# A four-tap convolution in a delta-rule kernel: the oldest tap of nine of ten head pairs goes from VectorE to ScalarE and GpSimd

## The edit

ScalarE, after it has written the newest tap of a head, writes the oldest one scaled by its weight to a new buffer `oldest` (two, by the parity of the pair). VectorE does the correction and two taps. GpSimd adds `oldest` to `cv` when VectorE has finished the pair, and silu waits for that as well. Pair 3, the last of the keys, stays as it was. On GpSimd the gathers of expert rows are given out two at a time between the additions, and the power (`key_powers`) comes after the addition of pair 5. The matrix `W` now shares the space of `lanes`, which makes room.

```diff
+        SPLIT = (0, 1, 2, 4, 5, 6, 7, 8, 9)
...
+            def first_taps(m, j, h):
+                last = A(conv(j)[:, h, :], pair_bank(m, j)[:, h, :], ACT.Copy, scale=cw[:, 2 * j + h, TAPS - 1:TAPS])
+                if j in SPLIT:
+                    last = A(by_lane(oldest[:, j % 2, h, :])[:, :, TAPS - 1:LT], by_lane(pair_bank(m, j)[:, h, :])[:, :, 0:LT - TAPS + 1],
+                             ACT.Copy, scale=cw[:, 2 * j + h, 0:1])
+                last.then_inc(s["tap3_done"], 1)
...
             def silu(m, par, j):
...
                 wait(act, "taps_done", PAIRS * m + j + 1)
+                if j in SPLIT:
+                    wait(act, "oldest_added", splits(m, j) + 1)
...
+            def last_tap(j):
+                return TAPS - 2 if j in SPLIT else TAPS - 1
...
-                for d in range(1, TAPS):
+                for d in range(1, last_tap(j) + 1):
...
+            def add_oldest(m, j):
+                wait(G, "tap3_done", 2 * (PAIRS * m + j) + 2)
+                wait(G, "taps_done", PAIRS * m + j + 1)
+                late = pair_by_lane(conv(j))[:, :, :, TAPS - 1:LT]
+                G.tensor_tensor(late, late, pair_by_lane(oldest[:, j % 2])[:, :, :, TAPS - 1:LT], op=ALU.add).then_inc(s["oldest_added"], 1)
...
             def after_keys(f, par, more):
+                rows = gather(f)
+                add_oldest(f, 4)
                 if more:
                     key_halo(f + 1)
+                next(rows)
+                add_oldest(f, 5)
                 key_powers(f)
-                gather(f)
+                for j in range(6, 10):
+                    next(rows)
+                    add_oldest(f, j)
+                for _ in rows:
+                    pass
...
             def scan(m, par, f, last):
...
                     squares(m, c)
...
+                    if more and c in SPLIT:
+                        add_oldest(f, c)
                     if c < 3:
                         read(m, par, c + 1, 1)
                     factor(m, c)
```

More of the change, by code:

```diff
@@ L774, in attention @@
         xt = sb("xt", [P, DC, GT])
-        kT = sb("kT", [P, 2, H, GT]); qT = sb("qT", [P, H, GT]); vc = sb("vc", [P, VC, GT]); cv = sb("cv", [P, 2, 2, GT]); sq = sb("sq", [P, 2, GT])
+        kT = sb("kT", [P, 2, H, GT]); qT = sb("qT", [P, H, GT]); vc = sb("vc", [P, VC, GT]); cv = sb("cv", [P, 2, 2, GT]); oldest = sb("oldest", [P, 2, 2, GT]); sq = sb("sq", [P, 2, GT])
         tails = sb("tails", [P, QKV, LANES, 3]); corr = sb("corr", [P, QKV, LANES, 3]); ctmp = sb("ctmp", [P, QKV, LANES, 2])
@@ L786, in attention @@
         ks = sb("ks", [P, HV])[:, :]; osq = ks
-        R = sb("R", [P, HV]); W = sb("W", [P, H, 2, DV]); in_pair = sb("in_pair", [P, 2])
+        R = sb("R", [P, HV]); W = lanes[:, :, :].rearrange("p i j -> p (i j)").rearrange("p (h k v) -> p h k v", h=H, k=2); in_pair = sb("in_pair", [P, 2])
         t2 = sb("t2", [P, HV]); O = sb("O", [P, HV]); O3 = sb("O3", [P, HV])
@@ L805, in attention @@
             "gpsimd": "wt_done sidx_done k_halo_step k_halo vq_halo_step vq_halo qg_ready knorm_done "
-                      "sd_half sd_done osq_done f_step f_done",
+                      "sd_half sd_done osq_done f_step f_done oldest_added",
         }
@@ L834, in attention, with splits @@
         TAP_OPS = 2 * TAPS - 1
+        SPLIT = (0, 1, 2, 4, 5, 6, 7, 8, 9)
+        def splits(m, j):
+            return len(SPLIT) * m + SPLIT.index(j)
         def conv_dst(j, par):
@@ L1269, in tap3 @@
                 for h in range(2):
-                    last = A(conv(j)[:, h, :], pair_bank(m, j)[:, h, :], ACT.Copy, scale=cw[:, 2 * j + h, TAPS - 1:TAPS])
-                last.then_inc(s["tap3_done"], 2)
+                    first_taps(m, j, h)
             def tap3_head(m, j, h):
@@ L1281, in tap3_head @@
                     tail.then_inc(s["tails_done"], 1)
-                A(conv(j)[:, h, :], pair_bank(m, j)[:, h, :], ACT.Copy, scale=cw[:, 2 * j + h, TAPS - 1:TAPS]).then_inc(s["tap3_done"], 1)
+                first_taps(m, j, h)
             def silu(m, par, j):
@@ L1462, in tap @@
                                               in1=late, op0=ALU.mult, op1=ALU.add)
-                last.then_inc(s["taps_done" if h == 1 and d == TAPS - 1 else "tap"], 1)
+                last.then_inc(s["taps_done" if h == 1 and d == last_tap(j) else "tap"], 1)
             def taps(m, par, j):
@@ L1469, in taps @@
                 wait(dve, "k_halo" if j < KP else "vq_halo", m + 1)
-                head_correction(m, j, 0, 2, 2)
+                begun = TAP_OPS + 1 - 2 * last_tap(j)
+                head_correction(m, j, 0, 2, begun)
                 yield
-                for d in range(1, TAPS):
+                for d in range(1, last_tap(j) + 1):
                     for h in range(2):
-                        wait(dve, "tap", i + 2 if d == 1 else i + 2 + 2 * (d - 2) + h + 1)
+                        wait(dve, "tap", i + begun if d == 1 else i + begun + 2 * (d - 2) + h + 1)
                         tap(m, j, h, d)
@@ L1482, in head_taps @@
                 wait(dve, "k_halo", m + 1)
-                head_correction(m, j, h, h + 1, 1)
+                begun = TAPS - last_tap(j)
+                head_correction(m, j, h, h + 1, begun)
                 yield
-                for d in range(1, TAPS):
-                    wait(dve, "tap", i + d)
+                for d in range(1, last_tap(j) + 1):
+                    wait(dve, "tap", i + begun + d - 1)
                     tap(m, j, h, d)
@@ L1772, in gather @@
                 apart(G)
+                yield
                 for c in range(GROUP):
+                    yield
                     for k in range(2):
@@ L1814, in after_keys @@
             def after_keys(f, par, more):
+                rows = gather(f)
+                add_oldest(f, 4)
                 if more:
                     key_halo(f + 1)
+                next(rows)
+                add_oldest(f, 5)
                 key_powers(f)
-                gather(f)
+                for j in range(6, 10):
[3 more added lines that the diff above has]
+                    pass
             def first():
                 decay_sums(0, 0, 0)
+                add_oldest(0, 0)
                 decay_sums(0, 0, 1)
+                add_oldest(0, 1)
+                add_oldest(0, 2)
                 read(0, 0, 0, 0)
```

## The computation

```python
def short_conv(x, w):                      # 4 taps, causal, per channel
    Kc = w.shape[-1]
    xp = jnp.pad(x, ((0, 0), (Kc - 1, 0), (0, 0))).transpose(0, 2, 1)
    y = lax.conv_general_dilated(xp, w[:, None, :], (1,), 'VALID', feature_group_count=w.shape[0])
    return jax.nn.silu(y.transpose(0, 2, 1))
...
q = short_conv(x @ Wq, conv_q); k = short_conv(x @ Wk, conv_k); v = short_conv(x @ Wv, conv_v)
...
def step(S, inp):                          # per token, q and k normalised
    q_t, k_t, v_t, g_t, b_t = inp
    S = S * jnp.exp(g_t)[..., None, None]
    u = (v_t - jnp.einsum('bhk,bhkv->bhv', k_t, S)) * b_t[..., None]
    S = S + jnp.einsum('bhk,bhv->bhkv', k_t, u)
    o_t = jnp.einsum('bhk,bhkv->bhv', q_t, S)
    return (S, o_t)
```

## Baseline

| what | value |
|---|---|
| profiled execution, its time | 2698.07 us |
| its span in the trace | 2696.3 us |
| mean granted TensorE clock | 0.972 of full speed |
| TensorE busy in the span | 2209.9 us (82%) |
| VectorE busy | 1897.0 us (70%) |
| ScalarE busy | 1301.1 us (48%) |
| GpSimd busy | 1137.6 us (42%) |
| 1510 to 1620 us, about one group: TensorE, VectorE, ScalarE, GpSimd busy | 97.93, 101.57, 67.80, 47.18 us |

### Profiler output for the unedited kernel

One profiled execution on the slowest core, in us unless ns is written; L12 is line 12 of the kernel. 1 busy time (PEld: TensorE's weight loads), 2 busy tenths in 40 slices (PEclk: granted clock), 3 DMA queues, 4 the chain that ended last, 5 costly groups with the idle time before them and its releaser, 6 DMA issues. The chain is left out here.

```text
span 2696.3 us, 93822 instructions
## 1 busy us (share of the span) xinstructions
PE 2209.9 (82%) x36541; PEld 1556.1 (58%) x36542; DVE 1897.0 (70%) x3913; ACT 1301.1 (48%) x3667; POOL 1137.6 (42%) x1146
## 2 busy tenths in 40 slices
PE   3443269999999688889888898898888988889887
PEld 3333259999999345655555555555554555545546
DVE  4333522222223598999988999989988998989985
ACT  0000024444434366665665666656655566565662
POOL 3434624444444334436335253362442624526333
PEclk9999979999999899999999999999999999999998
DMA  4322532222222010010010100101001001010000
GB/s 141 120 92 100 194 124 72 72 72 72 72 70 70 24 31 21 25 43 22 24 32 14 43 22 25 43 17 30 22 24 43 21 26 29 18 43 22 24 23 21
DMA packets 105643, 135.04 MB, mean 50 GB/s; under 512 B 39360, under 2 KB 78816, under 8 KB 105056
## 3 DMA queue, kind: packets, MB, share of 16 engines
q0 software_dynamic: 23552, 61.38, 7.3%
q1 hardware_dynamic: 62448, 40.55, 5.6%
q10 hardware_dynamic: 19312, 28.33, 3.0%
HBM read 76.18 MB, written 54.00 MB: 48 GB/s over the span
## 5 line engine op out<-in xcount | busy, mean ns | idle before, releaser
L1461 DVE SCALAR_TENSOR_TENSOR att_cv<-att_psA,att_cw,att_cv 128x508 f32<-128x508 f32 (+2 forms) x660 | 479.3, 738 | 7.6
L999 PE MATMUL att_psA<-att_xt,att_wqkv 128*128 128x512 f32 x880 | 432.2, 624 | 17.0 <-DMA att_xt<-xn_cols 12.6
L1795 POOL TENSOR_TENSOR att_Sd<-att_S,att_mst 128x1024 f32<-128x1024 f32 x128 | 242.8, 1902 | 464.3 <-DVE att_S L1575 441.1
L734 PE MATMUL moe_psHT<-moe_xT,moe_w1s 128*128 128x128 f32 x2176 | 268.7, 277 | 0.0
L999 PEld LDWEIGHTS att_psA<-att_xt,att_wqkv 128*128 128x128 f32 x880 | 157.3, 194 | 185.2 <-issue 162.4
L744 PE MATMUL moe_psY<-moe_w,moe_hT 128*128 x1088 | 257.9, 380 | 0.0
L734 PEld LDWEIGHTS moe_psHT<-moe_xT,moe_w1s 128*128 128x128 f32 x2176 | 257.1, 194 | 0.2
L675 ACT ACTIVATE moe_hT<-moe_psHT,moe_b1T 128x128 f32<-128x128 f32 x544 | 155.1, 368 | 202.3 <-PE moe_psHT L734 202.3
L701 DVE TENSOR_TENSOR moe_y<-moe_psY,moe_b2b 128x256 f32<-128x256 f32 x136 | 57.8, 425 | 271.5 <-PE moe_psY L744 161.3
L1461 DVE SCALAR_TENSOR_TENSOR att_cv<-att_psC,att_cw,att_cv 128x508 f32<-128x508 f32 (+2 forms) x300 | 214.5, 736 | 0.6
L744 PEld LDWEIGHTS moe_psY<-moe_w,moe_hT 128*128 128x128 f32 x1088 | 197.0, 191 | 21.3
(11 more groups left out here) (247 smaller groups left out, 4419.3 us busy)
## 6 DMA issues: line engine op xcount, KB each, us to landing
expert_out<-moe_y POOLq DMA_DIRECT2D x136, 128.0 KB
route_x_in<-in_L_attn_x_dram SPq DMA_DIRECT2D x64, 128.0 KB, 3.9
xn_rows<-route_xn ACTq DMA_DIRECT2D x16, 512.0 KB, 3.8
xn_cols<-route_xnT ACTq DMA_DIRECT2D x16, 512.0 KB, 3.1
moe_w<-in_L_ffn_W_dram ACTq DMA_DIRECT2D x2, 4096.0 KB, 30.1
att_xt<-xn_cols SPq DMA_DIRECT2D x16, 512.0 KB, 4.2
att_xr<-in_L_attn_x_dram SPq DMA_DIRECT2D x64, 128.0 KB, 2.7
out_dram<-att_xr SPq DMA_DIRECT2D x256, 32.0 KB
```

The lines of the kernel that those rows point to most:

```text
L734: last = nc.tensor.matmul(psHT[par][:, c * P:(c + 1) * P], w1s[:, par, d, c * P:(c + 1) * P], xT[:, par, d], start=(d == 0), stop=(d == DC ...
L999: last = MM(pair_bank(m, j)[:, h, :], wqkv[:, c, (2 * j + h) * P:(2 * j + h + 1) * P], xt[:, c, :], start=(c == 0), stop=(c == DC - 1))
L1461: last = V.scalar_tensor_tensor(out=late, in0=by_lane(pair_bank(m, j)[:, h, :])[:, :, 0:LT - d], scalar=cw[:, 2 * j + h, TAPS - 1 - d:TAPS ...
L1795: G.tensor_tensor(new, old, bc(mst[:, par, c, 4:4 + LANES, hs], 3, DV), op=ALU.mult).then_inc(s["sd_done" if two else "sd_half"], 1)
```

## Timing with the edit

New time over old: 1.0816, so slower.

The kernel became slower: 2919.36 us, the median of ten executions (2911.99 to 2934.78), against 2700.04 us before, a ratio of 1.0816 with a 95% interval of 1.0794 to 1.0838. That is 219 us, or 13.7 us in each of the 16 groups, where the prediction had 11 us in all.

A forecast was written before the change was run, and what follows sets the result against it. VectorE was taken to bound the attention: 13.2 us a group saved, but the inversion 4 to 5 us longer and the scan keeping 3 to 4 us, net about 0.7 us a group worse, 11 in all: 2711 us, range 2620 to 2780.

The forecast's parts named there:

- VectorE bounds the kernel in the attention, 13.2 us a group are to be had: Attention: VectorE, busy 101.57 of 110 us a group, sets the pace; 18 taps of 0.733 us fewer save 13.2 us.
- pair 9's correction: Timeline before: copy ended at 1512.49, correction began at 1512.58, read as no slack in the loop to speak of.
- The copies: ScalarE: 18 scaled copies a group of 0.63 us each, counted as 1.26 us more in a pair's loop.
- The loop: Inversion: taps, addition, silu, first taps take 5.8 us against VectorE's 4.5; VectorE idles 1 to 2 us in six pairs.
- The power: GpSimd in the inversion: pair 6 sits behind the power of 5.44 us, so VectorE idles some 4 us more.
- The links left over: End of the inversion: with 12 fewer taps, 8 more links of about 0.4 us run after the last pair, 3 us.
- GpSimd in the way of VectorE: Inversion: GpSimd delays VectorE's links; one took 1.11 us beside a GpSimd product, not about 0.4; no total given.
- The scan: Pairs 0 to 2, in the scan, should keep 3 to 4 of their 4.4 us gain.
- a gain of 211 us: VectorE in the attention: 13.2 us a group saved by fewer taps, over 16 groups, if nothing else ended later.

## Review

### Why the prediction was wrong, point by point

**The main cause.** The time taken off VectorE was worth nothing in this order of instructions, so all that was put in its place was loss. With the oldest tap left out of the result, 18 taps of 0.733 us a group fewer on VectorE and nothing in their place, the kernel took 2704.4 us, against 2702.1 us before. With ScalarE's scaled copies added it took 2805.1 us (101 us more), and with GpSimd's additions and the wait for them 2919.4 us (114 us more).

**"VectorE bounds the kernel in the attention, 13.2 us a group are to be had"** is the step that failed, and the range fell with it. It was read from a busy share: 101.57 of 110 us. That share said how much work VectorE had, not what it waited for. In the stretch of the inversion TensorE is nearly as busy, as the windows of one inversion and the scan after it show in the kernel before (start:end, length, busy us of TensorE, its weight loads, VectorE, ScalarE, GpSimd with instruction counts, then the granted clock, the DMA share and GB/s):

```profile
1474.85:1535.38 60.53, 52.35 (x729) 29.50 (x729) 53.78 (x122) 35.10 (x96) 19.77 (x19) 0.94 0.15 44
1535.38:1584.76 49.38, 46.24 (x1299) 31.68 (x1298) 46.19 (x75) 31.90 (x88) 27.38 (x24) 1.00 0.03 8
```

The pairs come to VectorE when TensorE has projected them and ScalarE has written the first taps, and with fewer taps they came at the same times: ScalarE began on pair 9 35.3 us after the inversion's start, against 35.5. VectorE, which takes its program in order, then stood 9.2 us in each inversion, instead of 2.3, before its corrections (its first operation on each pair), with links (the small operations of the inversion's chain) behind them that it couldn't run. A kernel that puts more links ahead of each correction wasn't tried, so it stays open what the removal is worth in another order. The Trainium skill, in "Perfetto Trace Analysis", section "Identifying the Most-Contended Engine", has the engine with the highest occupancy optimized first, and judges TensorE's headroom by other measures than its matmul busy share. Here VectorE was busy longest in the inversion (53.78 us, TensorE 52.35) and its relief gave nothing, so for this kernel the measurement decides against that order of work.

The forecast also took pair 9's correction, which began right after the first taps, as the sign of a loop through silu without slack. In that inversion of the kernel before, ScalarE had done the silu that the loop waits for at 1510.48 and then stood 0.66 us until TensorE had projected pair 9:

```profile
1509.22 1.26 ACT L1294 ACTIVATE att_qT<-att_cv 128x512 f32<-128x512 f32 x2
1511.14 0.19 ACT L1268 ACTIVATE att_tails<-att_psA 128x24 f32<-128x24 f32 x1 [0.66 <-PE att_psA L999]
```

**The copies** were counted as 1.26 us in the loop of a pair, and not for the work that ScalarE hands on later. They were nearly half of the loss. The 48% for ScalarE over the whole span hid the second half of the inversion, where it works almost without a gap and hands over to TensorE (the squares from which TensorE sums the query norms) and to VectorE (the first taps). In the kernel before, the room for the copies of pairs 8 and 9 was

```profile
1503.65:1526.25 22.60, 17.93 (x198) 10.42 (x196) 21.98 (x48) 20.04 (x63) 1.07 (x1) 1.00 0.10 30
```

with ScalarE busy 20.04 of 22.60 us. The change also raises the count that VectorE waits for only after the copies, which VectorE doesn't read: with the copies and no additions its correction began 2.6 us after ScalarE started on a pair, where it was 1.4 us without copies in pairs 6 to 9. With the copies alone the inversion grew by 4.84 us and the scan by 1.19 us against the kernel without the tap: 16 x 4.84 + 15 x 1.19 = 95 of the 101 us. Putting TensorE's projection of pair 9 ahead of the norms that wait for ScalarE gave 22 us of them back (2782.8 us), and nothing where there were no copies (2705.9 us). Between those two kernels 77 us remain, and how they divide among the things that ScalarE hands over is open.

**The loop** (taps, addition, silu, first taps of the next pair but one) of 5.8 us against 4.5 us of VectorE's work, with an idle time of 1 to 2 us in each of six pairs, looked confirmed: VectorE idled 10.9 us an inversion before the corrections with the change. But it idled 9.2 us without any copy or addition. Most of that idle time only shows that the work had gone, not who took the time. **The power** on GpSimd, said to hold up pair 6 by some 4 us, did come first (in one inversion the addition of pair 6 began as the power ended). But VectorE waited only 1.6 us before pair 6; its longest wait was before pair 9, 5.1 us on average, and that was 5.2 us with the copies alone, without additions. So no run shows the 4 us.

**The links left over** after the last pair, put at 3 us, were about 4 us: from the last tap of pair 9 to the inversion's end it is 17.3 us before and 21.6 us with the tap dropped. That step held in kind.

**GpSimd in the way of VectorE** was named but not sized. With the change the second operation of each step of the inversion's chain, an addition, takes 14.4 us an inversion instead of 10.1, the corrections 2.7 instead of 1.1, and the residuals of the scan (a subtraction on VectorE) 5.2 instead of 2.2: 8.9 us a group. The Trainium skill, in "SBUF — State Buffer", section "SBUF: two separate sides", says that a VectorE operation with two SBUF inputs and a GpSimd operation that reads SBUF exclude each other for the whole instruction; the trace agrees: a link normally of 0.31 us took 2.31 us beside an addition and ended 0.17 us after it. It agrees on reading as well: with GpSimd writing zeros instead, these additions of the chain were at 328 ns on average, against 336 before and 479 with the change.

**The scan** was to keep 3 to 4 of the 4.4 us that its pairs 0 to 2 save. It gave 1.7 us with the tap dropped (50.29 to 48.57), and lost 4.3 us with the change. In the scan the addition stands in GpSimd's order ahead of the multiplication of the state, pushes that onto the residual, which is on the path to the next chunk's solve, and holds silu and so the next first taps. With GpSimd writing zeros and silu waiting the scan was 54.02 us, with GpSimd adding constants and silu not waiting 54.80 us, against 49.76 us with the copies alone. What the two share is the place in GpSimd's order; a kernel with that place and neither wait nor reads wasn't run, so this reading is argued. In the whole kernel the first cost 80 us over the copies alone and the second 64 us, and both together, in the change, only 114 us, which fits a part that they share.

The direction was the forecast's, at 0.48 slower against 0.40 faster, but not for its reasons; the size was off by a factor of 20, as a gain of 211 us stood in its sum that did not exist. Without that gain the sum would give 222 us, close to the measured 219 by luck: it holds a wait behind the power that no run shows, and only 1.26 us in the loop for the copies, which cost 101 us.

### What to carry to other kernels

Before moving work off an engine that is 92% busy, take the work out entirely, leave the result incomplete, and time it: that one run says what the removal is worth in this order of instructions, before any cost of the new place, and here it was nothing. It says nothing of a kernel in which the rest is put in a new order too. Where engines hand pairs to each other in program order, compare when each pair arrives, not how busy the engine is; an engine that takes its work in order turns saved work into waits if the next item isn't there. And read the second engine's load in the stretch where the work would land, not over the span: ScalarE's 48% over all was 89% in the second half of the inversion. And raise a count as soon as what its reader needs is done, not after further work that the reader doesn't use (what that would save here wasn't tried).

### What had not been expected of the hardware

TensorE's clock fell after some of its waits and not after others. In one inversion of the changed kernel TensorE stood 3.77 us before the norms, and the projection of pair 9 took 5.40 us, where it took 3.70 us elsewhere; the windows before, over and after it show the granted clock (the third number from the end):

```profile
1575.00:1584.70 9.70, 5.93 (x36) 2.69 (x32) 6.91 (x12) 7.81 (x18) 9.09 (x5) 1.00 0.09 27
1585.10:1590.30 5.20, 5.20 (x12) 2.16 (x9) 3.06 (x7) 3.08 (x12) 3.82 (x3) 0.67 0.17 50
1591.00:1595.00 4.00, 2.37 (x20) 0.69 (x14) 1.90 (x5) 4.00 (x10) 1.40 (x2) 1.00 0.24 70
```

So part of that projection ran at 1.2 GHz, the lower of two levels, with 2.4 GHz on either side, and it took 1.7 us longer. With ScalarE's copies alone the same projection took 3.70 us in one inversion after a wait of 3.61 us, with 1.00 granted over it, so a wait of that length isn't always followed by the fall. Over the whole span the clock was 0.936 after and 0.972 before. It is not the main cause: TensorE, with the same 36541 matmuls, was busy 2300.2 us against 2209.9 before, 90 us more where the kernel took 217 us longer, and 2255.0 us with the copies alone against 2214.2 with the tap left out, 41 of 101 us. What the lower clock held of the loss within that was not separated.
